# Attention: the read's scale folded into the value's norm, reads formed in turned layout, turns staggered over more ticks, another order on ScalarE

## The chip, the cores and the metric

One core of a Trainium2 chip runs the whole program. The metric is the device time of one launch in microseconds, all phases included. Everything is float32.

## The reference

```python
h = tok_ref(x, ...)                       # Fourier operator on images: 128 images x 64 rows x 64
h = concatenate([h, txt], axis=1)         # 128 x 96 x 64
h = h + attn_ref(layernorm(h), E, Dx, Dy)
h = h + ffn_ref(layernorm(h), ...)        # shared and routed experts

def attn step(x_state, rho, v_prev):      # scanned over the 96 tokens of each batch row
    x_t = 0.97 * x_state + relu(v_prev @ Dx.T)
    x_t = x_t / sum(abs(x_t))             # n = 256
    a_star = einsum('bdn,bn->bd', rho, x_t)            # the read
    y_t = relu(ln(a_star) @ Dy.T) * relu(x_t)
    v_star = ln(y_t @ E.T)                             # the value
    rho = 0.97 * rho + ln(v_prev)[:, :, None] * x_t[:, None, :]
    # ln(x) = (x - mean) * rsqrt(var + 1e-5), over d = 64
```

## The kernel before

The image operator takes the first two thirds of the launch; then come the token phases: norm, update, decay, attention, gate and expert. The attention phase takes 16 steps of 8 batch rows. In each, PE multiplies the state with itself (`scores`), DVE applies the decay, PE forms the read (96 tokens x 8 x 64), DVE norms it, PE turns it, ACT copies it out, PE multiplies it with Dy, DVE gates it, and PE multiplies it with E to the value; the value is normed, added to the residual, that row is normed again, turned and multiplied with the router's weights. The steps are software-pipelined in `ticks`: in tick k the read of step k, the value of step k-1 and the row of step k-2 share one pass of mean, variance, square root and reciprocal on 96x24 statistics. Semaphores order the engines; PE's product for the value waits for all four gated outputs of its tick, and the first turn waits for the norm of the read.

Of the kernel before, what the change touches and what calls it, by code (L numbers as in the profile page):

```python
# [12 lines left out]
P = 128  # L13
# [1344 lines left out]
def token_norm_phase(nc, sems, W, h_img, txt, d, le_dram):  # L1358
# [5 lines left out]
    with ExitStack() as ctx:  # L1364
# [3 lines left out]
        rawy = ctx.enter_context(nc.sbuf_tensor("t_rawy", [P, 2, D], F32))  # L1368
# [5 lines left out]
        def _(eng):  # L1374
# [5 lines left out]
            eng.dma_start(rawy[:, :, :], d["Dy"].rearrange("(q p) d -> p q d", p=P)).then_inc(s.w_in, 16)  # L1380
# [9 lines left out]
        def _(pe):  # L1390
            pe.wait_ge(s.w_in, 64)
# [21 lines left out]
        def _(dve):  # L1413
            ve = nc.vector
            c = Chain(dve, s.step)
            c.then(ve.memset(W["ones"][:, :], 1.0))
            dve.wait_ge(s.pe_step, 1)
            c.then(ve.tensor_copy(W["DxT"][:, :], ps[:, 0:2, :].rearrange("p q n -> p (q n)")))
            c.then(ve.tensor_copy(W["DyT"][:, :], ps[0:D, 2:4, :].rearrange("p q n -> p (q n)")))
# [213 lines left out]

def attention_phase(nc, sems, W, h_img, txt, coef, le_dram, e2t_dram):
# [11 lines left out]
    NORM = 8  # L1646
    with ExitStack() as ctx:
# [7 lines left out]
        la = sb("la", [T, NB, D])  # L1655
        lat = sb("lat", [D, CT])
        y = sb("y", [P, 2, CT])
        vn = sb("vn", [T, NB, D])
        e2 = sb("e2", [T, NB, D])
        e2t = sb("e2t", [D, 2, CT])  # L1660
# [3 lines left out]
        ps_s = [ctx.enter_context(nc.psum_tensor(f"at_ps{b}", [T, CH], F32)) for b in range(2)]  # L1664
        ps_a = ctx.enter_context(nc.psum_tensor("at_pa", [T, CH], F32))
        ps_t = [ctx.enter_context(nc.psum_tensor(f"at_pt{b}", [T, CH], F32)) for b in range(2)]
# [6 lines left out]
        def valid(step):  # L1673
            return not isinstance(step, int) or 0 <= step < n

        @block.sync
        def _(eng):
# [3 lines left out]
            def body(k, par, r):  # L1681
# [7 lines left out]
                j = k - 2  # L1689
                if valid(j):  # L1690
                    at_least(eng, s.uo_ready, j - 1)
                    eng.nop(nofuse=True)
                    at_least(eng, s.pw_done, 2 * (j - 1))
                    eng.nop(nofuse=True)
                    eng.dma_start(hb[0:S, par], hv[j]).then_inc(h_in[par], 16)
                    eng.dma_start(hb[S:T, par], tv[j]).then_inc(h_in[par], 16)
# [4 lines left out]
        def _(pool):  # L1701
# [9 lines left out]
            def body(k, par, r):  # L1711
                j = k - 2
                if valid(j):
                    pool.wait_ge(s.step, NORM * (k + 1))
                    at_least(pool, s.tt_done, 2 * j)
                    gp.tensor_tensor(e2[:, :, :], hb[:, par], spread_over(w[:, par, 0, ROW], D), ALU.subtract)\
                        .then_inc(s.pw_done, 1)
                    pool.wait_ge(s.pw_done, 2 * j + 1)
                    gp.tensor_tensor(e2[:, :, :], e2[:, :, :], spread_over(w[:, par, 5, ROW], D), ALU.mult)\
                        .then_inc(s.pw_done, 1)  # L1720
                j = k - 1
                if valid(j):

                    pool.wait_ge(h_in[1 - par], 32 * (r + par))
                    pool.wait_ge(s.hq_done, 2 * j + 2)
                    gp.tensor_tensor(hb[:, 1 - par], hb[:, 1 - par], vn[:, :, :], ALU.add).then_inc(s.hq_ready, 1)
                if valid(k + 2):
                    scale(k + 2, par, r + 1)
# [6 lines left out]
        def _(act):  # L1735
            def body(k, par, r):
                act.wait_ge(s.aggr, k + 1)
                nc.scalar.activation(w[:, par, 4], w[:, par, 3], ACT.Sqrt).then_inc(s.act_step, 1)
                if valid(k):

                    at_least(act, s.mix_done, 4 * k)
                    for q in range(2):
                        act.wait_ge(s.t2_done, 2 * k + q + 1)
                        nc.scalar.copy(lat[:, HT * q:HT * q + HT], ps_t[q][0:D, 0:HT]).then_inc(s.a2_ready, 1)
                j = k - 2
                if valid(j):
                    act.wait_ge(s.hq_ready, j + 1)
                    nc.scalar.copy(W["h2"][:, bass.ds(NB * j, NB), :], hb[:, par]).then_inc(s.uo_ready, 1)
                    at_least(act, e_out[par], 16 * (r - 1))
                    for q in range(2):  # L1750
                        act.wait_ge(s.tt_done, 2 * j + q + 1)
                        nc.scalar.copy(e2t[:, par, HT * q:HT * q + HT], ps_t[q][0:D, 0:HT]).then_inc(s.t_ready, 1)
                    act.wait_ge(s.t_ready, 2 * j + 2)
                    act.dma_start(e2t_dram[:, bass.ds(CT * j, CT)], e2t[:, par, :]).then_inc(e_out[par], 16)
                    act.wait_ge(s.um_done, j + 1)
                    nc.scalar.copy(W["gate"][:, bass.ds(NB * j, NB), :], logits.rearrange("p (b e) -> p b e", b=NB))\
                        .then_inc(s.sp_ready, 1)

            ticks(act, n, body)
            act.wait_ge(s.u_out0, 8 * n)  # L1760
            act.wait_ge(s.u_out1, 8 * n)

        @block.vector
        def _(dve):
            ve = nc.vector

            def stats(src, cols):
                for b in range(NB):
                    ve.bn_stats(st[:, cols.start + b, :], src[:, b, :]).then_inc(s.st_done, 1)

            def stats_count(k):
                if isinstance(k, int) and (k == 0 or k >= n):
                    return NB if k == 0 else 3 * NB * n - NB * (n + 1 - k)
                return 3 * NB * k

            def norm(src, out, par, cols, sem, j):
                ve.tensor_tensor(out[:, :, :], src, spread_over(w[:, par, 0, cols], D), ALU.subtract).then_inc(sem, 1)
                dve.wait_ge(sem, 2 * j + 1)
                ve.tensor_tensor(out[:, :, :], out[:, :, :], spread_over(w[:, par, 5, cols], D), ALU.mult)\
                    .then_inc(sem, 1)  # L1780

            def scan(j, par):

                for q in range(2):
                    dve.wait_ge(s.a_ready, 2 * j + q + 1)
                    at_least(dve, s.ix_done, j - 1)
# [3 lines left out]
            def decay_scores(j):  # L1790
                decay = W["decay"][:, :].rearrange("s (o t) -> s o t", o=1).broadcast_to([T, 4, T])
                for q in range(2):
                    dve.wait_ge(s.fy_done, 2 * j + q + 1)
                    ve.tensor_tensor(sc[:, HT * q:HT * q + HT].rearrange("s (b t) -> s b t", b=4),
                                     ps_s[q][:, 0:HT].rearrange("s (b t) -> s b t", b=4), decay, ALU.mult)\
                        .then_inc(s.s_ready, 1)

            def outputs(k, par, q):

                for hh in range(2):  # L1800
                    cols = slice(HT * hh, HT * hh + HT)
                    dve.wait_ge(s.mix_done, 4 * k + 2 * q + hh + 1)
                    ve.scalar_tensor_tensor(out=y[:, q, cols], in0=ps_y[hh][:, 0:HT], scalar=0.0,
                                            in1=x[:, par, q, cols], op0=ALU.max, op1=ALU.mult).then_inc(s.mix_low, 1)

            def body(k, par, r):
                if valid(k - 2):
                    dve.wait_ge(s.hq_ready, k - 1)
                    stats(hb[:, par], ROW)
                if valid(k):  # L1810
                    dve.wait_ge(s.fx_done, k + 1)
                    stats(ps_a[:, :].rearrange("t (b d) -> t b d", b=NB), READ)
                if valid(k - 1):
                    dve.wait_ge(s.ix_done, k)
                    stats(ps_v[:, :].rearrange("t (b d) -> t b d", b=NB), VALUE)
                dve.wait_ge(s.st_done, stats_count(k))
                at_least(dve, s.pw_done, 2 * (k - 3))
                c = Chain(dve, s.step, NORM * k)
                norm_statistics(nc, c, st, w[:, par])
                dve.sem_inc(s.aggr, 1)  # L1820
                dve.wait_ge(s.act_step, k + 1)
                c.then(ve.reciprocal(w[:, par, 5], w[:, par, 4]))
                assert c.n == NORM
                if valid(k):
                    norm(ps_a[:, :].rearrange("t (b d) -> t b d", b=NB), la, par, READ, s.vt_ready, k)
                if valid(k + 1):
                    scan(k + 1, 1 - par)
                j = k - 1
                if valid(j):
                    at_least(dve, s.hq_ready, j)  # L1830
# [443 lines left out]
```

## Time and profile before

| | us |
|---|---|
| time, median of 3 (lowest to highest) | 2938.12 (2926.35 to 2938.52) |
| time of the profiled execution | 2931.59 |
| its span | 2929.8 |
| PE matmul busy in the span | 2402.7 (82%) |
| DVE busy | 1992.7 (68%) |
| ACT busy | 971.0 (33%) |
| POOL busy | 576.3 (20%) |
| first and last square root of the attention phase, start | 2069.11, 2404.63 |
| DVE busy, 2200 to 2250 us | 33.97 |
| ACT busy, 2200 to 2250 us | 6.33 |
| POOL busy, 2200 to 2250 us | 25.76 |

Busy is time in which an engine executes; the rest of the span it waits. The shares are averages over very different phases. The square root on ACT runs once in each tick, so the distance of its starts is the length of a tick.

### The profile page before, as it was taken

What the parts mean: (1) busy time and instruction counts of PE and PEld (TensorE: products, weight loads), DVE (VectorE), ACT (ScalarE), POOL (GpSimd) and SP (SyncE); (2) the same over time, 40 slices, a digit from 0 to 9 for tenths busy, and PEclk for the clock granted to TensorE, in tenths of its full rate; (3) what the DMA queues carried; (4) which work ended last, traced back from release to release, by engine and by line L of the source; (5) the groups of instructions that cost most, each with busy time, mean ns of one, the idle gap of its engine ahead of it and who ended that gap; (6) DMA issues with size and microseconds to landing.
All of it is one profiled execution on the core that took longest, in us unless ns stands there. A gap on an engine that the chain in (4) does not pass through costs nothing. (4 is left out here: it accounts for less than half of the span.)

```text
span 2929.8 us, 190550 instructions
## 1 busy us (share of the span) xinstructions
PE 2402.7 (82%) x88014; PEld 1495.1 (51%) x88014; DVE 1992.7 (68%) x3154; ACT 971.0 (33%) x1524; POOL 576.3 (20%) x651
## 2 busy tenths in 40 slices
PE   5799999879999988899999758325678773899999
PEld 3466666546666654566666412112566661444444
DVE  6588888657888866688888600173666756577776
ACT  4333333343333325233333400011011110577776
POOL 1043412103342210244321000000345530000000
PEclk9799999989999998999999879758677766999999
DMA  3267666438999962799998479720222210878886
GB/s 81 69 159 175 166 161 164 119 99 279 323 320 317 308 198 79 256 324 324 314 315 260 151 247 428 206 68 21 69 63 70 61 23 17 135 140 139 142 140 110
DMA packets 252490, 515.67 MB, mean 176 GB/s; under 512 B 77263, under 2 KB 124687, under 8 KB 231503
## 3 DMA queue, kind: packets, MB, share of 16 engines
q1 hardware_dynamic: 245800, 505.23, 61.0%
q10 hardware_dynamic: 6519, 8.12, 1.3%
q8 instruction: 113, 1.85, 0.3%
q14 instruction: 58, 0.48, 0.0%
HBM read 298.47 MB, written 214.78 MB: 175 GB/s over the span
## 5 line engine op out<-in xcount | busy, mean ns | idle before, releaser
L906 ACT ACTIVATE p_v<-p_ps,k_scale_bias 128x1024 f32<-128x1024 f32 x384 | 441.8, 1200 | 887.5 <-PE p_ps L777 868.6
L887 POOL COPY k_xm<-p_sp 64x288 f32<-64x288 f32 x372 | 260.6, 700 | 1179.1 <-DVE p_sp L310 1162.9
L300 DVE STREAM_TRANSPOSE p_vt<-p_v 128x1024 f32<-128x1024 f32 x384 | 451.2, 1213 | 6.9 <-ACT p_v L906 6.9
L777 PEld LDWEIGHTS p_ps<-k_idfty,p_t 32*64 32x64 f32 x24576 | 291.9, 135 | 181.4 <-issue 181.4
L2129 DVE TENSOR_TENSOR x_ht<-x_ht,x_mask 128x384 f32<-128x384 f32 x512 | 262.2, 555 | 141.8 <-ACT x_ht L2100 102.0
L2100 ACT ACTIVATE x_ht<-x_ph,w_b 128x384 f32<-128x384 f32 x576 | 303.3, 578 | 135.0 <-PE x_ph L2152 135.0
L777 PE MATMUL p_ps<-k_idfty,p_t 32*64 32x64 f32 x24576 | 319.5, 236 | 15.1 <-issue 15.1
L305 DVE STREAM_TRANSPOSE p_at<-p_ps 128x1024 f32<-128x1024 f32 x192 | 228.5, 1229 | 151.9 <-PE p_ps L278 151.9
L786 PEld LDWEIGHTS p_ps<-p_vt 128*32 128x32 f32 x24576 | 219.7, 109 | 98.1 <-issue 98.1
L2168 PE MATMUL x_pe<-x_ht,w_w 64*64 64x384 f32 x2304 | 242.2, 486 | 13.1 <-DVE x_ht L2129 9.5
L278 PE MATMUL p_ps<-p_vt,k_dfty 32*32 32x512 f32 x6144 | 232.2, 620 | 20.5 <-DVE p_vt L300 15.3
L2152 PE MATMUL x_ph<-x_et,w_w 64*64 64x384 f32 x2304 | 243.6, 491 | 6.3 <-DMA x_et<-expert_inputs 6.3
L765 DVE STREAM_TRANSPOSE p_t<-p_ps 128x1024 f32<-128x1024 f32 x192 | 225.7, 1212 | 28.1 <-PE p_ps L758 27.9
L786 PE MATMUL p_ps<-p_vt 128*32 128x32 f32 x24576 | 231.3, 199 | 15.7 <-issue 15.6
L289 PE MATMUL p_ps<-p_at,k_dftx 32*64 32x192 f32 x6144 | 157.5, 335 | 37.3 <-DVE p_at L305 32.3
L758 PE MATMUL p_ps<-p_yt,k_idftx 64*32 64x192 f32 x6336 | 161.6, 341 | 18.1 <-DVE p_yt L799 10.2
L1012 PE MATMUL p_ps<-p_v,k_wbd 32*32 32x512 f32 x4096 | 154.5, 609 | 4.8 <-issue 4.0
L289 PEld LDWEIGHTS p_ps<-p_at,k_dftx 32*64 32x64 f32 x6144 | 123.4, 133 | 51.7 <-issue 51.1
L2168 PEld LDWEIGHTS x_pe<-x_ht,w_w 64*64 64x64 f32 x2304 | 90.4, 134 | 113.8 <-issue 109.0
L799 DVE STREAM_TRANSPOSE p_yt<-k_xm 128x768 f32<-128x768 f32 x96 | 146.7, 1528 | 0.0
L1709 POOL TENSOR_TENSOR w_x<-w_x,at_cf 128x768 f32 (+1 forms) x32 | 60.0, 1895 | 433.6 <-DMA at_cf<-state_coefficients 433.6
L758 PEld LDWEIGHTS p_ps<-p_yt,k_idftx 64*32 64x32 f32 x6336 | 115.8, 110 | 52.9 <-issue 45.9
(311 smaller groups left out, 2802.5 us busy)
## 6 DMA issues: line engine op xcount, KB each, us to landing
field<-p_v SPq DMA_DIRECT2D x768, 256.0 KB, 5.2
p_v<-field SPq DMA_DIRECT2D x128, 1024.0 KB
x_mask<-expert_weights SPq DMA_DIRECT2D x32, 1536.0 KB, 14.6
l_v<-field SPq DMA_DIRECT2D x16, 2048.0 KB, 26.2
k_xm<-field SPq DMA_DIRECT2D x12, 2048.0 KB, 28.9
at_cf<-state_coefficients SPq DMA_DIRECT2D x32, 384.0 KB
k_mixw<-field SPq DMA_DIRECT2D x4, 2048.0 KB, 26.7
k_mixw<-in_L_tok_fw_dram SPq DMA_DIRECT2D x48, 144.0 KB, 3.7
```

Of the source, the lines that this page charges most:

```text
L278: ins = nc.tensor.matmul(ps[C * g:C * g + C, a, :], K["dfty"][rows, t, :], rhs, start=(t == 0), stop=(t == 1))
L289: ins = nc.tensor.matmul(ps[64 * j:64 * j + 64, g, 0:6 * C], K["dftx"][rows, s, t, :], at[rows, s, :, 16 * t + 6 * j:16 * t + 6 * j + 6], ...
L300: return nc.vector.transpose(cols(vt), cols(px.rearrange("p (g m) -> p g m", g=G)))
L758: ins = nc.tensor.matmul(ps[C * g:C * g + C, 2 * s + j, 192 * t:192 * t + 192], K["idftx"][rows, t, C * s:C * s + C], yt[rows, :, g, :], s ...
L777: ins = nc.tensor.matmul(ps[64 * a1:64 * a1 + 64, g, col:col + S], lines, K["idfty"][rows, :], start=False, stop=True, skip_group_check=True)
L786: ins = nc.tensor.matmul(ps[C * (k % 4):C * (k % 4) + C, :], block, block, start=(k < 4), stop=(k >= P - 4))
L887: nc.gpsimd.tensor_copy(view[64 * k:64 * k + 64, :, j, :, G * i:G * i + G], sp[64 * j:64 * j + 64, :, :, 16 * k:16 * k + M1].rearrange("p ...
L906: nc.scalar.activation(field[:, 2 * q:2 * q + 2, CH * half:CH * half + CH], ps[:, e, 2 * q:2 * q + 2, :], ACT.Relu, bias=bias, scale=scale ...
L2100: nc.scalar.activation(ht[:, j % 6, :], ps_h[(2 * par + j) % 4][:, 0:CT], ACT.Gelu, bias=b1[:, j // 2, j % 2:j % 2 + 1]).then_inc(s.a_read ...
L2129: ve.tensor_tensor(h, h, mask[:, par, j // 2 - 1, :], ALU.mult).then_inc(s.t_ready, 1)
L2152: ins = nc.tensor.matmul(ps_h[(2 * par + 2 * e + half) % 4][D * c:D * c + D, 0:CT], w1[rows, e, at:at + D], et[rows, par, :], start=True, ...
L2168: ins = nc.tensor.matmul(ps_e[D * half:D * half + D, par, c, 0:CT], w2[rows, e, half, :], ht[rows, (2 * e + half) % 6, :], start=(e == 0), ...
```

## The change

The mean over d is taken out of Dy once, in the norm phase, and the read goes to Dy without its own norm; a scale of a whole row passes through relu and the product, so it is undone by the value's norm, whose eps becomes EPS times (variance + EPS) of the read. The read is computed twice on PE: in the old form, for its statistics alone, and in turned form, two batch rows on the two halves of the partitions (`ps_l`). Its turn is dropped. The value is copied from PSUM on ACT, and ACT applies the norms of value and row, 8 activations each with scale and bias; DVE's two norms (subtract, multiply) and POOL's norm of the row go. A tick's outputs of q = 0 come ahead of the statistics, those of q = 1 behind; the scan runs two steps ahead; the row's turn and logits come one tick later, so there are 19 ticks in place of 18, six of them unrolled in front of the loop in place of four. Long runs of deleted lines, which stand in the kernel above, are left out of the diff.

```diff
-def norm_statistics(nc, chain, st, w):
+def norm_statistics(nc, chain, st, w, eps):
...
-    chain.then(ve.tensor_scalar(w[:, 2], w[:, 2], 1.0 / S, EPS, ALU.mult, ALU.add))
+    chain.then(ve.scalar_tensor_tensor(out=w[:, 2], in0=w[:, 2], scalar=1.0 / S, in1=eps, op0=ALU.mult, op1=ALU.add))
...
-            eng.dma_start(rawy[:, :, :], d["Dy"].rearrange("(q p) d -> p q d", p=P)).then_inc(s.w_in, 16)
+                eng.dma_start(rawy[:, :, side], d["Dy"].rearrange("(q p) d -> p q d", p=P)).then_inc(s.w_in, 16)
...
-                nc.tensor.transpose(ps[0:D, 2 + q, :], rawy[:, q, :], W["eye"][:, :])
+                nc.tensor.transpose(ps[:, 2 + q, :], rawy[:, q].rearrange("p h d -> p (h d)"), W["eye"][:, :])
...
+            rows = rawy[:, :, :, :].rearrange("p q h d -> p (q h) d")
+            dve.wait_ge(s.w_in, 80)
+            c.then(ve.tensor_reduce(rowy[:, :], rows, AX.X, ALU.add))
+            c.then(ve.tensor_scalar(rowy[:, :], rowy[:, :], 1.0 / D, None, ALU.mult))
+            c.then(ve.tensor_tensor(rows, rows, spread_over(rowy[:, :], D), ALU.subtract))
+            dve.sem_inc(s.wq_ready, 1)
...
+HEAD = 6
-    for k in range(4):
+    for k in range(HEAD):
         body(k, k % 2, k // 2)
-    if n > 6:
-        with eng.Fori(2, n // 2 - 1) as m:
+    if n > HEAD + 2:
+        with eng.Fori(HEAD // 2, n // 2 - 1) as m:
             body(2 * m, 0, m)
             body(2 * m + 1, 1, m)
-    for k in range(max(4, n - 2), n + 2):
+    for k in range(max(HEAD, n - 2), n + 3):
         body(k, k % 2, k // 2)
...
-    NORM = 8
+    NORM = 10
...
-        logits = ps_t[1][:, HT:HT + 8 * NB]
+        logits = [t[0:T, HT:HT + 4 * 8] for t in (ps_t, ps_l)]
...
+        def every_second(t, h):
+            return t.rearrange("p (i h t) -> p h i t", h=2, t=T)[:, h]
...
+                if valid(k + 2):
+                    scale(k + 2, par, r + 1)
                 j = k - 1
                 if valid(j):
-
                     pool.wait_ge(h_in[1 - par], 32 * (r + par))
...
+                    pool.wait_ge(s.hq_done, j + 1)
+                    gp.tensor_tensor(hb[:, 1 - par], hb[:, 1 - par], vr[:, :, :], ALU.add).then_inc(s.hq_ready, 1)
...
+            def normed(out, src, par, cols, sem):
+                for b in range(NB):
+                    at = cols.start + b
+                    ins = nc.scalar.activation(out[:, b, :], src[:, b, :], ACT.Identity, bias=w[:, par, 1, at:at + 1], scale=w[:, par, 5, at:at + 1])
+                ins.then_inc(sem, 1)
+
             def body(k, par, r):
                 act.wait_ge(s.aggr, k + 1)
                 nc.scalar.activation(w[:, par, 4], w[:, par, 3], ACT.Sqrt).then_inc(s.act_step, 1)
+                if valid(k + 1):
+                    act.wait_ge(s.t2_done, k + 2)
+                    nc.scalar.copy(lat[:, 1 - par, :], ps_l[:, 0:HT]).then_inc(s.a2_ready, 1)
+                j = k - 1
+                if valid(j):
+                    act.wait_ge(s.wq_ready, k + 1)
+                    normed(vr, vr, par, VALUE, s.hq_done)
+                j = k - 3
+                if valid(j):
+                    act.wait_ge(s.tt_done, j + 1)
+                    at_least(act, e_out[1 - par], 32 * (r - 2 + par))
+                    nc.scalar.copy(e2t[:, 1 - par, :], ps_t[:, 0:HT]).then_inc(s.t_ready, 1)
                 if valid(k):
...
+                    act.wait_ge(s.ix_done, k + 1)
+                    at_least(act, s.hq_ready, k)
+                    nc.scalar.copy(vr[:, :, :].rearrange("t b d -> t (b d)"), ps_v[:, :]).then_inc(s.yo_ready, 1)
+                if valid(j):
+                    act.wait_ge(s.t_ready, j + 1)
+                    for h in range(2):
+                        act.dma_start(e2t_dram[:, bass.ds(CT * j + HT * h, HT)], e2t[D * h:D * h + D, 1 - par, :]).then_inc(e_out[1 - par], 16)
                 j = k - 2
                 if valid(j):
+                    act.wait_ge(s.wq_ready, k + 1)
+                    normed(e2, hb[:, par], par, ROW, s.pw_done)
+                j = k - 3
+                if valid(j):
+                    act.wait_ge(s.um_done, j + 1)
+                    for h in range(2):
+                        nc.scalar.copy(W["gate"][:, bass.ds(NB * j + 4 * h, 4), :], logits[h].rearrange("p (b e) -> p b e", b=4))\
+                            .then_inc(s.sp_ready, 1)
+                j = k - 1
+                if valid(j):
                     act.wait_ge(s.hq_ready, j + 1)
...
+                    nc.scalar.copy(W["h2"][:, bass.ds(NB * j, NB), :], hb[:, 1 - par]).then_inc(s.uo_ready, 1)
+
...
+            def decay_scores(j, q):
                 decay = W["decay"][:, :].rearrange("s (o t) -> s o t", o=1).broadcast_to([T, 4, T])
...
+                dve.wait_ge(s.fy_done, 2 * j + q + 1)
+                at_least(dve, s.fx_done, j)
+                ve.tensor_tensor(sc[:, HT * q:HT * q + HT].rearrange("s (b t) -> s b t", b=4),
+                                 ps_s[q][0:T, 0:HT].rearrange("s (b t) -> s b t", b=4), decay, ALU.mult)\
+                    .then_inc(s.s_ready, 1)
 
             def outputs(k, par, q):
...
+                at_least(dve, s.ix_done, k)
+                for h in range(2):
+                    dve.wait_ge(s.mix_done, 4 * k + 2 * q + h + 1)
+                    ve.scalar_tensor_tensor(out=every_second(y[:, q, :], h), in0=(ps_y, ps_s)[q][h][:, 0:HT].rearrange("p (i t) -> p i t", t=T),
+                                            scalar=0.0, in1=every_second(x[:, par, q, :], h), op0=ALU.max, op1=ALU.mult).then_inc(s.mix_low, 1)
 
             def body(k, par, r):
+                if valid(k):
+                    dve.wait_ge(s.fx_done, k + 1)
+                    stats(ps_a[:, :].rearrange("t (b d) -> t b d", b=NB), READ, s.vt_ready)
                 if valid(k - 2):
                     dve.wait_ge(s.hq_ready, k - 1)
...
+                    stats(hb[:, par], ROW, s.st_done)
                 if valid(k - 1):
...
+                    dve.wait_ge(s.yo_ready, k)
+                    stats(vr, VALUE, s.st_done)
                 if valid(k + 1):
...
+                    decay_scores(k + 1, 0)
                 if valid(k):
                     outputs(k, par, 0)
                 if valid(k + 1):
-                    decay_scores(k + 1)
+                    decay_scores(k + 1, 1)
+                at_least(dve, s.hq_done, k - 2)
+                at_least(dve, s.pw_done, k - 3)
+                if valid(k):
+                    dve.wait_ge(s.vt_ready, NB * (k + 1))
+                at_least(dve, s.st_done, min(NB * (2 * k - 1), 2 * NB * n) if isinstance(k, int) else NB * (2 * k - 1))
+                c = Chain(dve, s.step, NORM * k)
+                norm_statistics(nc, c, st, w[:, par], eps[:, :])
+                dve.sem_inc(s.aggr, 1)
+                c.then(ve.tensor_scalar(eps[:, VALUE], w[:, par, 3, READ], EPS, None, ALU.mult))
+                dve.wait_ge(s.act_step, k + 1)
+                c.then(ve.reciprocal(w[:, par, 5], w[:, par, 4]))
+                c.then(ve.scalar_tensor_tensor(out=w[:, par, 1], in0=w[:, par, 0], scalar=-1.0, in1=w[:, par, 5], op0=ALU.mult, op1=ALU.mult))
+                dve.sem_inc(s.wq_ready, 1)
+                assert c.n == NORM
                 if valid(k):
                     outputs(k, par, 1)
+                if valid(k + 2):
+                    scan(k + 2, par)
 
...
             def scores(j, par):
                 pe.wait_ge(s.bn_done, 2 * j + 2)
+                at_least(pe, s.mix_low, 4 * (j - 1))
                 at_least(pe, s.s_ready, 2 * j)
+                pe.nop(nofuse=True)
                 for q in range(2):
                     for b in range(4):
                         t = HT * q + T * b
                         for half in range(2):
                             xb = x[:, par, half, t:t + T]
-                            ins = nc.tensor.matmul(ps_s[q][:, T * b:T * b + T], xb, xb, start=(half == 0), stop=(half == 1))
+                            ins = nc.tensor.matmul(ps_s[q][0:T, T * b:T * b + T], xb, xb, start=(half == 0), stop=(half == 1))
                     ins.then_inc(s.fy_done, 1)
 
-            def reads(j, par, r):
-                pe.wait_ge(s.s_ready, 2 * j + 2)
+            def reads(j, par, r, between):
                 pe.wait_ge(le_in[par], 16 * r + 16)
...
+                at_least(pe, s.a2_ready, j)
+                at_least(pe, s.sp_ready, 2 * (j - 4))
+                at_least(pe, s.vt_ready, NB * j)
+                for q in range(2):
+                    pe.wait_ge(s.s_ready, 2 * j + q + 1)
+                    pe.nop(nofuse=True)
+                    for b in range(4 * q, 4 * q + 4):
+                        h, i = b % 2, b // 2
+                        ins = nc.tensor.matmul(ps_l[D * h:D * h + D, T * i:T * i + T], le[:, par, b, :], sc[:, T * b:T * b + T],
+                                               start=True, stop=True)
+                    if q == 1:
+                        ins.then_inc(s.t2_done, 1)
+                    for b in range(4 * q, 4 * q + 4):
+                        ins = nc.tensor.matmul(ps_a[:, D * b:D * b + D], sc[:, T * b:T * b + T], le[:, par, b, :], start=True, stop=True)
+                    if q == 0:
+                        between()
                 ins.then_inc(s.fx_done, 1)
 
+            def rows_out(k, par, q):
+                for h in range(2):
+                    rows = slice(D * h, D * h + D)
+                    nc.tensor.matmul((ps_y, ps_s)[q][h][:, 0:HT], W["DyT"][rows, P * q:P * q + P], lat[rows, par, :], start=True, stop=True)\
+                        .then_inc(s.mix_done, 1)
+
             def body(k, par, r):
-                j = k - 2
+                j = k - 3
                 if valid(k):
-                    pe.wait_ge(s.vt_ready, 2 * k + 2)
-                    at_least(pe, s.t_ready, 2 * (k - 2))
+                    pe.wait_ge(s.a2_ready, k + 1)
+                    at_least(pe, s.mix_low, 4 * (k - 1) + 2)
                     pe.nop(nofuse=True)
...
+                    rows_out(k, par, 0)
                 if valid(k + 1):
+                    def second():
+                        if valid(k):
+                            pe.wait_ge(s.s_ready, 2 * (k + 2))
+                            pe.nop(nofuse=True)
+                            rows_out(k, par, 1)
+
                     scores(k + 1, 1 - par)
...
+                    reads(k + 1, 1 - par, r + par, second)
+                elif valid(k):
+                    pe.wait_ge(s.s_ready, 2 * n)
+                    pe.nop(nofuse=True)
+                    rows_out(k, par, 1)
                 if valid(j):
...
+                    pe.wait_ge(s.pw_done, j + 1)
+                    at_least(pe, s.t_ready, j)
+                    at_least(pe, s.sp_ready, 2 * j)
                     pe.nop(nofuse=True)
...
+                    for i in range(4):
+                        for h in range(2):
+                            ins = nc.tensor.matmul(ps_t[D * h:D * h + D, T * i:T * i + T], e2[:, 4 * h + i, :], W["eye"][0:T, 0:T],
+                                                   start=True, stop=True)
+                    ins.then_inc(s.tt_done, 1)
                 if valid(k):
                     pe.wait_ge(s.mix_low, 4 * k + 4)
-                    at_least(pe, s.hq_done, 2 * k - 1)
+                    at_least(pe, s.yo_ready, k)
+                    pe.nop(nofuse=True)
                     for b in range(NB):
                         for q in range(2):
                             ins = nc.tensor.matmul(ps_v[:, D * b:D * b + D], y[:, q, T * b:T * b + T], W["ET"][:, q, :],
                                                    start=(q == 0), stop=(q == 1))
                     ins.then_inc(s.ix_done, 1)
                 if valid(j):
...
+                    pe.wait_ge(s.t_ready, j + 1)
+                    if valid(k + 1):
+                        pe.wait_ge(s.a2_ready, k + 2)
+                    pe.nop(nofuse=True)
+                    for i in range(4):
+                        for h in range(2):
+                            rows = slice(D * h, D * h + D)
+                            ins = nc.tensor.matmul(logits[h][:, 8 * i:8 * i + 8], e2t[rows, 1 - par, T * i:T * i + T], W["Wr"][rows, :],
+                                                   start=True, stop=True)
                     ins.then_inc(s.um_done, 1)
 
```

## Rows read from the trace of the kernel before

**Rows 1.** Timeline of ScalarE: start, duration; the square roots of two neighbouring ticks.

```profile
2214.16 0.22 ACT L1738 ACTIVATE at_w<-at_w 96x24 f32<-96x24 f32 x1 [1.11 <-DVEq L1820]
2234.65 0.22 ACT L1738 ACTIVATE at_w<-at_w 96x24 f32<-96x24 f32 x1 [1.13 <-DVEq L1820]
```

**Rows 2.** Windows, 2200 to 2250 us: each engine's busy time, granted clock, DMA.

```profile
2200.00:2250.00 50.00, 42.04 (x309) 34.52 (x308) 33.97 (x107) 6.33 (x16) 25.76 (x14) 0.76 0.28 75
```

**Rows 3.** Groups by line, 1950 to 2350 us (14 ticks of attention).

```profile
L1884 PE MATMUL at_py<-at_lat,w_DyT 64*128 64x384 f32 x56 | 40.9, 883 | 0.0
...
L1891 PE MATMUL at_py<-at_lat,w_DyT 64*128 64x384 f32 x56 | 21.8, 509 | 0.0
L1870 PE MATMUL at_pa<-at_le,at_sc 96*96 96x64 f32 x224 | 21.2, 247 | 0.6 <-DVE at_sc L1794 0.6
L1851 PE MATMUL at_pt<-w_eye,at_la 96*64 96x96 f32 x112 | 20.5, 364 | 58.8 <-DVE at_la L1779 58.8
...
L1779 DVE TENSOR_TENSOR at_la<-at_la,at_w 96x512 f32<-96x512 f32 x14 | 12.8, 914 | 0.5
```

More of the change, by code:

```diff
@@ L1390, in _ @@
         def _(pe):
-            pe.wait_ge(s.w_in, 64)
+            pe.wait_ge(s.w_in, 80)
+            pe.wait_ge(s.wq_ready, 1)
             for q in range(2):
@@ L1663, in attention_phase @@
         w = sb("w", [T, 2, 6, 3 * NB])
-        ps_s = [ctx.enter_context(nc.psum_tensor(f"at_ps{b}", [T, CH], F32)) for b in range(2)]
+        eps = sb("eps", [T, 3 * NB])
+        ps_s = [ctx.enter_context(nc.psum_tensor(f"at_ps{b}", [P, CH], F32)) for b in range(2)]
         ps_a = ctx.enter_context(nc.psum_tensor("at_pa", [T, CH], F32))
-        ps_t = [ctx.enter_context(nc.psum_tensor(f"at_pt{b}", [T, CH], F32)) for b in range(2)]
+        ps_l = ctx.enter_context(nc.psum_tensor("at_pl", [P, CH], F32))
+        ps_t = ctx.enter_context(nc.psum_tensor("at_pt", [P, CH], F32))
         ps_y = [ctx.enter_context(nc.psum_tensor(f"at_py{b}", [P, CH], F32)) for b in range(2)]
         ps_v = ctx.enter_context(nc.psum_tensor("at_pv", [T, CH], F32))
-        logits = ps_t[1][:, HT:HT + 8 * NB]
+        logits = [t[0:T, HT:HT + 4 * 8] for t in (ps_t, ps_l)]
         cf_in, h_in, le_in, e_out = [s.u_in0, s.u_in1], [s.y_in0, s.y_in1], [s.sp_out0, s.sp_out1], [s.u_out0, s.u_out1]
@@ L1750, in body @@
[L1750 to L1757, printed above, removed]
+                    act.wait_ge(s.wq_ready, k + 1)
@@ L1759, in _ @@
+            act.wait_ge(s.t2_done, 1)
+            nc.scalar.copy(lat[:, 0, :], ps_l[:, 0:HT]).then_inc(s.a2_ready, 1)
             ticks(act, n, body)
-            act.wait_ge(s.u_out0, 8 * n)
-            act.wait_ge(s.u_out1, 8 * n)
+            act.wait_ge(s.u_out0, 16 * n)
+            act.wait_ge(s.u_out1, 16 * n)
         @block.vector
@@ L1765, in _, with stats @@
             ve = nc.vector
-            def stats(src, cols):
+            def stats(src, cols, sem):
                 for b in range(NB):
[L1769 to L1780, printed above, removed]
+                    ve.bn_stats(st[:, cols.start + b, :], src[:, b, :]).then_inc(sem, 1)
             def scan(j, par):
@@ L1813, in body @@
                 if valid(k - 1):
[L1814 to L1822, printed above, removed]
@@ L1823, in body @@
-                assert c.n == NORM
-                if valid(k):
-                    norm(ps_a[:, :].rearrange("t (b d) -> t b d", b=NB), la, par, READ, s.vt_ready, k)
-                if valid(k + 1):
[L1827 to L1830, printed above, removed]
-                    norm(ps_v[:, :].rearrange("t (b d) -> t b d", b=NB), vn, par, VALUE, s.hq_done, j)
+                    dve.wait_ge(s.yo_ready, k)
@@ L1847, in _ @@
         def _(pe):
-            def transposes(src, done):
-                for q in range(2):
-                    for b in range(4):
-                        ins = nc.tensor.transpose(ps_t[q][0:D, T * b:T * b + T], src[:, 4 * q + b, :], W["eye"][0:T, 0:T])
-                    ins.then_inc(done, 1)
             def scores(j, par):
                 pe.wait_ge(s.bn_done, 2 * j + 2)
+                at_least(pe, s.mix_low, 4 * (j - 1))
                 at_least(pe, s.s_ready, 2 * j)
+                pe.nop(nofuse=True)
                 for q in range(2):
@@ L1879, in body @@
                     pe.nop(nofuse=True)
-                    transposes(la, s.t2_done)
-                    for hh in range(2):
-                        pe.wait_ge(s.a2_ready, 2 * k + hh + 1)
-                        at_least(pe, s.mix_low, 4 * k + hh - 1)
-                        nc.tensor.matmul(ps_y[hh][:, 0:HT], W["DyT"][:, 0:P], lat[:, HT * hh:HT * hh + HT],
-                                         start=True, stop=True).then_inc(s.mix_done, 1)
-                if valid(k + 1):
-                    scores(k + 1, 1 - par)
@@ L1888, in body @@
-                if valid(k):
-                    for hh in range(2):
-                        pe.wait_ge(s.mix_low, 4 * k + hh + 1)
-                        nc.tensor.matmul(ps_y[hh][:, 0:HT], W["DyT"][:, P:2 * P], lat[:, HT * hh:HT * hh + HT],
-                                         start=True, stop=True).then_inc(s.mix_done, 1)
-                if valid(j):
-                    pe.wait_ge(s.pw_done, 2 * j + 2)
-                    if valid(k):
-                        pe.wait_ge(s.a2_ready, 2 * k + 2)
-                    else:
-                        at_least(pe, s.t_ready, 2 * j)
-                    at_least(pe, s.sp_ready, j)
-                    pe.nop(nofuse=True)
-                    transposes(e2, s.tt_done)
@@ L1912, in body @@
                 if valid(j):
-                    pe.wait_ge(s.t_ready, 2 * j + 2)
-                    for b in range(NB):
-                        ins = nc.tensor.matmul(logits[:, 8 * b:8 * b + 8], e2t[:, par, T * b:T * b + T], W["Wr"][:, :],
-                                               start=True, stop=True)
+                    pe.wait_ge(s.t_ready, j + 1)
[7 more added lines that the diff above has]
+                                                   start=True, stop=True)
                     ins.then_inc(s.um_done, 1)
             scores(0, 0)
-            reads(0, 0, 0)
+            reads(0, 0, 0, lambda: None)
             ticks(pe, n, body)
@@ L2218, in _ @@
         def _(eng):
-            eng.dma_start(W["Wr"][:, :], d["Wr"]).then_inc(sems.const_in, 16)
+            for half in range(2):
+                eng.dma_start(W["Wr"][D * half:D * half + D, :], d["Wr"]).then_inc(sems.const_in, 16)
             eng.dma_start(W["eye"][:, :], d["eye"]).then_inc(sems.const_in, 16)
-            eng.wait_ge(sems.const_in, 32)
+            eng.wait_ge(sems.const_in, 48)
     end_phase(nc, sems)
     with ExitStack() as c:
-        for name, shape in (("DxT", [P, 2 * P]), ("DyT", [D, 2 * P]), ("ET", [P, 2, D]), ("decay", [T, T]), ("ones", [P, 32])):
+        for name, shape in (("DxT", [P, 2 * P]), ("DyT", [P, 2 * P]), ("ET", [P, 2, D]), ("decay", [T, T]), ("ones", [P, 32])):
             W[name] = sb(name, shape, c)
```

72 lines of the change are left out of this document (18 added, 54 removed).

## The prediction

> Only the attention phase changes materially. One tick lasts 2234.65 - 2214.16 = 20.5 us [rows 1], and sixteen full ticks repeat. PE is busy 42.04 of 50 us there, DVE 33.97 [rows 2]: scaled to a tick, PE 17.2 us and DVE 13.9. So the tick is PE's work plus about 3.3 us in which PE waits, nearly all of it for the normed read: 58.8 us over 14 ticks, 4.2 us each, ahead of the turn [rows 3]. The statistics chain stands between one tick's read and everything PE may do next.
>
> The change feeds the read to PE without its norm, so that wait goes. The chain still stands ahead of the second outputs, but scores, reads and the row's turn lie beside it. PE's own work: minus the read's turn, 20.5 / 14 = 1.5 us; plus a turned read about as dear as the old one, 21.2 / 14 = 1.5 us; and the first product with Dy, now 40.9 / 14 = 2.9 us at a clock that has just been idle, should come near its twin's 21.8 / 14 = 1.6 us, because PE no longer stops before it [rows 3]. That gives 17.2 - 1.5 + 1.5 - 1.3 = 15.9 us. DVE drops four norm operations, the one on the read alone 12.8 / 14 = 0.9 us, and adds two tiny ones, so it stays below PE [rows 3]. Some 0.3 to 0.8 us of new hand-overs (outputs to the value's product, value copy to statistics) leave a tick of about 16.4 us: 4.1 us less, over 16 ticks 66 us. The additional tick at the end and the second scan in front cost some 5 to 8 us, while the slimmer draining ticks give a little back. Net gain about 62 us.
>
> The strongest way to the other side: the in-order queues close a new ring (outputs, value's product, ACT's copy, statistics, chain, outputs) with ACT's sixteen small activations in it, the tick stays at 20.5 us, and the extra tick makes it 2945 us.
>
> I expect 2876 us, with 2850 to 2905 as the range; chances 0.93 faster, 0.04 within 0.5%, 0.03 slower.

## The result, and the profile after

| | before | after |
|---|---|---|
| time, median | 2936.67 us (4 runs, 2926.35 to 2938.52) | 2834.75 us (4 runs, 2831.94 to 2844.13) |
| ratio | | 0.966 (95% interval 0.9634 to 0.9685) |
| span of the profiled execution | 2929.8 | 2842.0 |
| norm phase's load of Dx to the decay phase's scan | 147.8 us | 149.1 us |
| decay phase's scan to the gate phase's exponential (the attention phase, in the main) | 380.8 us | 274.2 us |
| tick, mean of seven settled ones | 20.51 us | 12.61 us |
| PE matmul busy, a tick | 16.54 | 11.67 |
| DVE busy, a tick | 14.39 | 11.37 |
| granted clock in them | 0.75 | 1.00 |

The launch is 102 us shorter at the medians. The attention phase lost 106.6 us. The profiled spans differ by 88 us only, because in that execution the image operator ended 10.9 us later than in the one of before and the gate and expert phases took 6.6 us longer, both in code that the change doesn't touch; with the 1.3 us between norm phase and decay phase, 10.9 + 6.6 + 1.3 - 106.6 = -87.8.

Two neighbouring square roots of ScalarE after the change (timeline: start, duration), to be held against [rows 1]:

```profile
2174.80 0.22 ACT L1749 ACTIVATE at_w<-at_w 96x24 f32<-96x24 f32 x1 [1.10 <-DVEq L1845]
...
2187.25 0.22 ACT L1749 ACTIVATE at_w<-at_w 96x24 f32<-96x24 f32 x1 [0.85 <-DVEq L1845]
```

The tick between them is 2187.25 - 2174.80 = 12.45 us, where it was 20.49. The windows of seven settled ticks, before and after (length; busy time of PE, PEld, DVE, ACT, POOL; granted clock; DMA share; GB/s):

```profile
2173.00:2316.60 143.60, 115.78 (x840) 94.28 (x840) 100.73 (x308) 19.20 (x49) 73.22 (x35) 0.75 0.25 67
```

```profile
2187.25:2275.52 88.27, 81.71 (x958) 69.17 (x957) 79.59 (x294) 54.08 (x162) 34.80 (x19) 1.00 0.37 99
```

PE stood idle for (143.60 - 115.78) / 7 = 3.97 us of a tick and now for (88.27 - 81.71) / 7 = 0.94; its busy time fell by 4.87 us, and the clock is the full one. DVE is busy for 79.59 / 88.27 = 90% of a tick, PE for 93%: both are close to the bound. The groups of after (2190 to 2275 us, not quite seven ticks) that answer to [rows 3]:

```profile
L1879 PE MATMUL at_ps<-at_x 128*96 128x96 f32 x224 | 20.7, 250 | 0.0
...
L1897 PE MATMUL at_pa<-at_le,at_sc 96*96 96x64 f32 x100 | 11.2, 254 | 0.0
...
L1892 PE MATMUL at_pl<-at_sc,at_le 96*64 96x96 f32 x104 | 7.2, 257 | 6.6 <-ACT w_gate L1778 3.1 <-DVE at_sc L1811 2.6 <-issue 0.8
...
L1905 PE MATMUL at_py<-at_lat,w_DyT 64*128 64x384 f32 x28 | 6.3, 525 | 0.0
...
L1935 PE MATMUL at_pt<-w_eye,at_e 96*64 96x96 f32 x110 | 6.0, 252 | 0.0
...
L1905 PE MATMUL at_ps<-at_lat,w_DyT 64*128 64x384 f32 x24 | 5.5, 535 | 0.0
```

A product with Dy of two times 384 columns (four instructions) now runs its two halves together:

```profile
2174.81 0.92 PE L1905 MATMUL at_ps<-at_lat,w_DyT 64*128 64x384 f32 x4
```

It takes 0.92 us, where before the second product of the tick took 1.55 and the first one 2.9. The turned read is the group that writes at_pl; the read's own turn is gone (L1935 turns the row). Who waited for what in those seven ticks, before and then after (engine and tile, releaser, us in total, times, longest):

```profile
PEld at_pt L1851 <- issue: 32.0, 14, 4.1
PE at_pt L1851 <- DVE at_la L1779: 27.8, 7, 4.0
```

```profile
PE at_pl L1892 <- ACT w_gate L1778: 3.1, 3, 1.1
PE at_pl L1892 <- DVE at_sc L1811: 2.6, 3, 0.9
DVE at_y L1819 <- PE at_ps L1905: 2.0, 7, 0.4
DVE at_sc L1811 <- PE at_ps L1879: 1.8, 7, 0.3
...
PE at_pl L1892 <- issue: 0.8, 1, 0.8
```

PE's 27.8 us behind the read's norm are gone. What PE waits for now comes to under 1 us a tick, at the reads: for the decayed scores, and for the gate copy that frees a bank.

### The profile page after: what moved, and what is told of

Its sections match the earlier page's. It is cut to its first block and busy times, and to the rows that moved or that the text cites. A ratio compares the mean times of both kernels' runs of the same rounds, so it can differ in the third digit from the quotient of the medians.

```text
span 2842.0 us, 191312 instructions
## 1 busy us (share of the span) xinstructions
PE 2335.1 (82%) x88270; PEld 1448.0 (51%) x88270; DVE 1962.0 (69%) x3140; ACT 1050.2 (37%) x1781; POOL 504.2 (18%) x619
## 5 line engine op out<-in xcount | busy, mean ns | idle before, releaser
L2208 PE MATMUL x_pe<-x_ht,w_w 64*64 64x384 f32 x2304 | 249.2, 488 | 12.5 <-DVE x_ht L2169 8.8
L2192 PE MATMUL x_ph<-x_et,w_w 64*64 64x384 f32 x2304 | 250.3, 492 | 10.9 <-DMA x_et<-expert_inputs 6.3
L765 DVE STREAM_TRANSPOSE p_t<-p_ps 128x1024 f32<-128x1024 f32 x192 | 225.7, 1211 | 27.9 <-PE p_ps L758 27.7
L2192 PEld LDWEIGHTS x_ph<-x_et,w_w 64*64 64x64 f32 x2304 | 89.9, 135 | 100.5 <-issue 94.4
## 6 DMA issues: line engine op xcount, KB each, us to landing
k_mixw<-field SPq DMA_DIRECT2D x4, 2048.0 KB, 27.1
```

The lines of the kernel that those rows point to most:

```text
L2192: ins = nc.tensor.matmul(ps_h[(2 * par + 2 * e + half) % 4][D * c:D * c + D, 0:CT], w1[rows, e, at:at + D], et[rows, par, :], start=True, ...
L2208: ins = nc.tensor.matmul(ps_e[D * half:D * half + D, par, c, 0:CT], w2[rows, e, half, :], ht[rows, (2 * e + half) % 6, :], start=(e == 0), ...
```

## The experiments

Each is timed beside the kernel before.

**The wait put back.** The products with Dy wait for the statistics again; DVE runs decay and outputs behind the chain of small operations that makes the norm's factors, as it then must, for they need what PE does behind that wait. No work is added; the dropped norms, the row halves and ACT's share stay as they are after the change.

```diff
-                if valid(k + 1):
-                    decay_scores(k + 1, 0)
-                if valid(k):
-                    outputs(k, par, 0)
-                if valid(k + 1):
-                    decay_scores(k + 1, 1)
                 at_least(dve, s.hq_done, k - 2)
...
                 assert c.n == NORM
+                if valid(k + 1):
+                    decay_scores(k + 1, 0)
+                if valid(k):
+                    outputs(k, par, 0)
+                if valid(k + 1):
+                    decay_scores(k + 1, 1)
                 if valid(k):
                     outputs(k, par, 1)
...
                 if valid(k):
+                    pe.wait_ge(s.wq_ready, k + 1)
                     pe.wait_ge(s.a2_ready, k + 1)
```

> The kernel after the change, with one thing put back: the read's product with Dy waits for the statistics chain again, and DVE runs decay and outputs behind the chain. No operation is added. Theory A (the read's independence of its norm is what shortened the tick, and the clock followed): the chain, both products with Dy, scores, reads and the value's product stand in one line again, about 3.4 + 0.9 + 3.0 + 0.6 + 1.7 + 0.9 + 1.7 + 0.9 + 2.9 + 0.6 + 1.1 = 17.7 us from the trace after, so the tick goes from 12.6 to 17 to 19 us, the granted clock falls below 1.0, and the launch takes 2900 to 2930 us. Theory B (the work taken off DVE and POOL and the products on two row halves are what shortened it): the tick stays under 15 us and the launch under 2875 us.

Measured: 2928.56 us, ratio to the kernel before 0.9979 (0.996 to 0.9998). Its square roots, the windows of seven ticks, its waits and its groups:

```profile
2231.34 0.22 ACT L1749 ACTIVATE at_w<-at_w 96x24 f32<-96x24 f32 x1
...
2251.79 0.22 ACT L1749 ACTIVATE at_w<-at_w 96x24 f32<-96x24 f32 x1
```

```profile
2190.59:2333.67 143.08, 100.75 (x952) 84.41 (x952) 89.40 (x294) 54.09 (x161) 37.89 (x21) 0.75 0.25 68
```

```profile
PE at_py L1905 <- DVEq L1844: 42.6, 7, 6.3
DVE at_sc L1811 <- PE at_ps L1879: 37.5, 14, 4.8
...
DVE at_y L1819 <- PE at_ps L1905: 11.1, 7, 1.6
```

```profile
L1879 PE MATMUL at_ps<-at_x 128*96 128x96 f32 x224 | 34.4, 346 | 0.0
...
L1905 PE MATMUL at_py<-at_lat,w_DyT 64*128 64x384 f32 x28 | 11.6, 916 | 42.6 <-DVEq L1844 42.6
...
L1905 PE MATMUL at_ps<-at_lat,w_DyT 64*128 64x384 f32 x28 | 6.4, 535 | 0.0
```

The tick is 20.45 us, as long as before the change, with 13% less PE work in it. PE is idle (143.08 - 100.75) / 7 = 6.05 us of a tick and busy 14.39: against the kernel after, 5.1 us more of waiting and 2.7 us more of work, and the 2.7 are the low clock (scores 34.4 / 7 = 4.9 us in place of 3.0, the first product 11.6 / 7 = 1.7 in place of 0.9). Theory A holds, with a tick that is longer than its 17 to 19 us; theory B falls: all that the change takes off the engines, without the independence of the read, is worth 0.2%. But the wait put back is longer than the old one, 6.1 us a tick (42.6 us in seven) in place of 4.0, since the new order puts DVE's scan of 3.4 us ahead of the statistics and not behind the norm. So the 0.2% are what the rest of the change brings with a wait that is about 2 us a tick longer; what it would bring beside a wait of the old length no run shows.

**Filler ahead of the norm, in the kernel before.**

```diff
                 if valid(k):
+                    for _ in range(32):
+                        nc.tensor.transpose(ps_t[0][0:T, HT:HT + T], W["eye"][0:T, 0:T], W["eye"][0:T, 0:T])
                     pe.wait_ge(s.vt_ready, 2 * k + 2)
```

> The kernel before the change, with 32 turns of a constant on TensorE ahead of the wait for the normed read, into unused columns; they fill the 4 us in which PE stands idle and change nothing that is used. Theory A1 (the idle stretch costs the clock, and the low clock costs more than the idle stretch's neighbour, the first product with Dy): the granted clock goes from 0.75 to near 1.0, scores from 4.46 to 3.0 us a tick, the first product with Dy from 2.9 to 1.6, the read's turn from 1.5 to 0.9, together 3.4 us, less what the filler overruns; tick 17 to 18 us, launch 2885 to 2905 us. Rival A2 (scores are slow for another reason, and only the product right behind the wait suffers, as forecast): tick 19 to 20.5 us, launch 2915 to 2940 us.

Measured: 2934.76 us, ratio 0.9985 (0.9965 to 1.0004); tick 20.5 us. Windows of one microsecond of PE (length, busy, granted clock, DMA share, GB/s):

```profile
2230.50:2231.50 1.00, 0.00 (x1) 1.00 0.00 0
2231.50:2232.50 1.00, 0.72 (x8) 1.00 0.00 0
2232.50:2233.50 1.00, 0.69 (x4) 0.88 0.00 0
2233.50:2234.50 1.00, 1.00 (x3) 0.50 0.00 0
...
2236.50:2237.50 1.00, 1.00 (x9) 0.50 0.10 23
...
2240.50:2241.50 1.00, 1.00 (x4) 1.00 0.97 307
```

The filler took 2.8 us of the 4, and PE still stood idle for over a microsecond ahead of the turn. The clock held for the turn (0.8 us, from 1.5) and fell behind it instead, over most of the first product (2.6 us, from 2.9) and scores (5.1 us, from 4.4). The time is the one that A2 named, but the run moved the low stretch and did not remove it, so it decides nothing between A1 and A2.

**Filler in three places of a tick, in the kernel before.** The filler writes into unused partitions of a PSUM tile that is made taller for it.

```diff
...
+            def filler(count):
+                for _ in range(count):
+                    nc.tensor.matmul(ps_t[0][96:P, HT:HT + T], W["eye"][0:T, 0:32], W["eye"][0:T, 0:T], start=True, stop=True)
...
                 if valid(k):
+                    filler(46)
                     pe.wait_ge(s.vt_ready, 2 * k + 2)
...
                     for hh in range(2):
+                        filler(8 - 4 * hh)
                         pe.wait_ge(s.a2_ready, 2 * k + hh + 1)
...
                 if valid(k + 1):
+                    filler(14)
                     scores(k + 1, 1 - par)
```

> The kernel before the change, with constant products on TensorE, 32 columns wide, into unused partitions, in all three places where PE stood idle in a tick: 46 ahead of the wait for the normed read, 8 and 4 ahead of the two halves of the first product with Dy, 14 ahead of scores. Nothing used is changed. In the run with 32 turns ahead of the norm alone the clock still fell to 0.5, now over scores (5.1 us), and the tick stayed at 20.5 us. Theory A1 (the low clock is a cost of its own, which follows any idle stretch of PE): the granted clock stays at 1.0, the read's turn, the first product and scores take 0.9, 1.6 and 3.0 us in place of 1.5, 2.9 and 4.5, and the tick is 17 to 18 us, launch 2880 to 2905 us; then some 3 us a tick of the gain of the change is the clock's. Rival A2 (the clock falls whatever PE does there, or the filler costs as much as it gives): tick 20 us or more, launch 2925 to 2945 us.

Measured: 3011.18 us, ratio 1.0282 (1.0238 to 1.0326). The filler overran its gaps by far, its settled ticks were 25.4 to 27.1 us. So its launch time says nothing on A1; what the run gives is PE's own work at the full clock, in four ticks:

```profile
2348.89:2450.66 101.77, 101.77 (x1057) 90.53 (x1056) 58.16 (x176) 10.57 (x28) 38.31 (x18) 1.00 0.13 35
```

Of these 101.77 us 50.42 are filler; the kernel's own matmuls are the sum of their lines, 55.7 us, 13.9 a tick, where the same matmuls took 17.1 a tick in the kernel before. (Lines overlap a little, so their sum is above the busy time, which was 16.5 there.)

**The same filler, less of it**: counts 20, 4 and 2, 5 in place of 46, 8 and 4, 14.

> The kernel before the change with the same filler products, fewer of them: 20 ahead of the wait for the normed read, 4 and 2 ahead of the two halves of the first product with Dy, 5 ahead of scores. In the longer form the clock held at 1.0 and PE's own work fell from 17.1 to 13.9 us a tick, but the filler overran its gaps and the tick was 25.5 us. One filler product took 0.2 us there, so these fill the gaps of 4.0, 0.8, 0.3 and 1.1 us about once. Theory A1 (the low clock behind the wait costs some 3 us a tick by itself): granted clock near 1.0, tick 17 to 18.5 us, launch 2885 to 2915 us. Rival A2 (the clock falls all the same or the time is not given back): tick 20 us or more, launch 2925 us or more.

Measured: 2928.4 us, ratio 0.9971 (0.9954 to 0.9989). Two square roots, then the windows of eight ticks and of the one behind them:

```profile
2239.70 0.22 ACT L1738 ACTIVATE at_w<-at_w 96x24 f32<-96x24 f32 x1 [1.13 <-DVEq L1820]
...
2259.05 0.22 ACT L1738 ACTIVATE at_w<-at_w 96x24 f32<-96x24 f32 x1 [1.11 <-DVEq L1820]
```

```profile
2143.09:2297.66 154.57, 150.05 (x1451) 127.24 (x1450) 115.08 (x352) 21.15 (x56) 83.74 (x40) 1.00 0.26 72
2297.66:2324.33 26.67, 26.67 (x193) 22.13 (x192) 14.54 (x44) 2.75 (x8) 10.45 (x5) 0.71 0.19 52
```

With the clock at 1.00 PE's own work is again 13.9 us a tick, 3.2 less than before, but the tick is 19.3 us, 1.2 less than before: neither A1's 17 to 18.5 nor A2's 20. The filler ahead of the norm did no harm: PE still waited 0.6 us a tick for the norm behind it. The filler behind the norm did, for in the kernel before PE had no idle time there: the 27.8 us ahead of the turn were all that it had in seven ticks. The rows of one tick, with DVE's scan, which scores need:

```profile
2241.95 3.39 DVE L1787 TENSOR_TENSOR_SCAN at_x<-at_cf,w_x 128x768 f32<-128x768 f32 x2
...
2243.02 0.85 PE L1856 MATMUL at_pt<-w_eye 96*32 96x96 f32 x8
...
2244.64 0.52 PE L1856 MATMUL at_pt<-w_eye 96*32 96x96 f32 x4
...
2245.93 1.01 PE L1856 MATMUL at_pt<-w_eye 96*32 96x96 f32 x10
```

The scan was done at 2245.3, and without these 2.4 us of filler PE could have begun scores then; it began them at 2246.9. In all eight ticks they start 1.5 us behind the scan's end. So the 1.2 us are what the clock gives less what the filler costs. An estimate from these rows is at most 1.2 + 1.5 = 2.7 us for the clock alone, a tick of about 17.8 us and so in A1's range, if the clock held without that filler, which was not run. Three ticks fell out of line: two early ones took 22.9 and 22.2 us at a granted clock of 0.78 and 0.85, one in the middle 26.7 us at 0.71, so the launch shows only 0.3%. What the low clock costs by itself lies between 1.2 and some 2.7 us a tick; the runs don't say it more closely.

**Both row halves of TensorE from one half, in the kernel after.** The reads and rows of the upper half are left out of the result; the number of instructions is the same.

```diff
-                    rows = slice(D * h, D * h + D)
+                    rows = slice(0, D)
                     nc.tensor.matmul((ps_y, ps_s)[q][h][:, 0:HT], W["DyT"][rows, P * q:P * q + P], lat[rows, par, :], start=True, stop=True)\
...
-                            rows = slice(D * h, D * h + D)
+                            rows = slice(0, D)
                             ins = nc.tensor.matmul(logits[h][:, 8 * i:8 * i + 8], e2t[rows, 1 - par, T * i:T * i + T], W["Wr"][rows, :],
```

> The kernel after the change, with both products with Dy and the logits of a pair taken from the lower 64 partitions alone (the upper half's reads and rows are left out of the result); same number of instructions. Theory C (the two row halves of TensorE overlap, and PE still bounds the tick): the four instructions of a product go from 0.92 to about 1.55 us, the logits from 0.85 to 1.5, together 1.9 us more of PE a tick; tick 14.0 to 14.5 us, launch about 2855 to 2865 us. Rival D (DVE bounds the tick after the change): PE has about 0.9 us of waits to give, so the tick grows by 0.3 to 1.0 us, launch 2838 to 2850 us. If the halves don't overlap at all: no difference.

Measured: 2844.87 us, ratio 0.9683 (0.9644 to 0.9723), by the medians 10 us above the kernel after; the two intervals overlap. Three ticks in its windows, then the four behind them; and PE's groups in the first three:

```profile
2160.73:2201.35 40.62, 40.52 (x410) 33.59 (x409) 34.18 (x126) 23.18 (x70) 17.32 (x9) 1.00 0.40 102
2201.35:2266.56 65.21, 65.21 (x546) 53.70 (x545) 45.89 (x168) 30.89 (x92) 23.00 (x12) 0.82 0.31 85
```

```profile
L1905 PE MATMUL at_ps<-at_lat,w_DyT 64*128 64x384 f32 x14 | 5.5, 505 | 0.0
...
L1905 PE MATMUL at_py<-at_lat,w_DyT 64*128 64x384 f32 x12 | 4.6, 503 | 0.0
L1955 PE MATMUL at_pt<-w_Wr,at_e2t 64*96 64x8 f32 x24 | 3.8, 229 | 0.0
L1955 PE MATMUL at_pl<-w_Wr,at_e2t 64*96 64x8 f32 x24 | 3.7, 226 | 0.0
```

The two products took 9.16 us in three ticks, 3.05 each tick in place of 12.76 / 7 = 1.82, the logits 4.57 / 3 = 1.52 in place of 0.85. So the halves do overlap, and that is worth 1.9 us of PE a tick. At full clock the tick grew by 0.9 us only, to 13.5, because PE had 0.94 us of waits to give: rival D's size. PE is then never idle (40.52 of 40.62) and bounds the tick. What else bounds the tick of the kernel after is not shown; DVE, busy for 90% of it, is the likeliest. The launch time is no clean measure of the halves, since four of the ticks ran at a lower clock.

**Four more DVE operations behind the scan, in the kernel after.**

```diff
...
                 if valid(k + 2):
                     scan(k + 2, par)
+                for i in range(4):
+                    c.then(ve.tensor_tensor(pad[:, 1], pad[:, 0], spread_over(W["ones"][0:T, 0:NB], D), ALU.mult))
```

> The kernel after the change, with four more DVE operations of the form of the dropped norms (96x512 multiplied by a spread factor, on a tile that nothing reads) behind the scan of each tick, about 2.7 to 3.1 us. Theory D (DVE bounds the tick after the change: 11.4 us of work in 12.6): the tick grows by 2.5 to 3.1 us to 15.1 to 15.7, launch 2876 to 2892 us. Theory C (PE bounds it, and DVE has over a microsecond of slack): the tick grows by less than 1.8 us, launch under 2865 us.

Measured: 2920.38 us, ratio 0.9959 (0.9941 to 0.9978); 19.8 us a tick where theory D said 15.1 to 15.7 and theory C less than 14.4. Its windows of six ticks, and the operations of one tick on DVE, behind its outputs, and on POOL (timelines):

```profile
2185.64:2304.72 119.08, 93.89 (x808) 80.42 (x808) 111.13 (x276) 46.36 (x139) 31.02 (x18) 0.76 0.26 70
```

```profile
2207.69 3.41 DVE L1805 TENSOR_TENSOR_SCAN at_x<-at_cf,w_x 128x768 f32<-128x768 f32 x2
2211.02 5.22 DVE L1857 TENSOR_TENSOR at_pad<-at_pad,w_ones 96x512 f32<-96x512 f32 x1
```

```profile
2210.01 2.15 POOL L1734 TENSOR_TENSOR at_h<-at_h,at_vr 96x512 f32<-96x512 f32 x1 [15.74 <-ACT at_vr L1745]
2212.12 3.57 POOL L1725 TENSOR_TENSOR w_x<-w_x,at_cf 128x768 f32 x2
```

The rows show the two scans and the first of the four added operations. Three of the four take 0.69 us, the first takes 5.22: it began while POOL was at work and ended 0.5 us after POOL. The added work is 2.7 us and the stall 4.5, together the 7.2 us of the tick. So the run shows that DVE's time is on the tick's ring (it was busy 93% of it, PE 79% at a clock of 0.76), but it can't say how much slack DVE had.

## Why the prediction was right in direction and too small

The forecast was 2876 us, with a range of 2850 to 2905; the launch took 2834.75, 102 us less than before instead of about 60.

**The main cause of the gain: the read no longer waits for its own norm.** That was forecast, and it is shown. In the kernel before, TensorE (PE) stood idle ahead of the normed read's turn for 27.8 us in seven ticks; after, for none. With a wait for the norm put back into the kernel after the change (the products with Dy wait for the statistics, decay and outputs come behind them, everything else stays), the launch took 2928.56 us and the tick 20.45 us, against 2834.75 and 12.61 without the wait and 20.51 before the change. All the rest of the change, the dropped norms on DVE and POOL, the dropped turn, the overlapping products, ACT's new share, brings 0.2% when that wait is there. The wait put back is 6.1 us a tick and the old one was 4.0, so this shows that the gain hangs on the wait, and not that the rest is worthless beside a wait of the old length.

**The step that failed: PE's own work, forecast at 15.9 us a tick, is 11.7.** The prediction took the busy time of before, 17.2 us, for work that would stay, exchanged the read's turn for a turned read of the same price, and sped up one product only. Two terms were mis-sized in the main.

- The clock. The forecast let the first product with Dy alone return to the full clock, 1.3 us. But the granted clock stood at 0.75 over the tick, and by windows of a microsecond in the kernel before it was 0.50 from one microsecond into the idle stretch until most of scores was done, 10 us later (length, PE busy, granted clock, DMA share, GB/s):

```profile
2233.50:2234.50 1.00, 0.00 (x0) 0.97 0.00 0
2234.50:2235.50 1.00, 0.00 (x0) 0.50 0.00 0
...
2243.50:2244.50 1.00, 1.00 (x8) 0.50 0.71 166
2244.50:2245.50 1.00, 1.00 (x13) 0.91 0.92 258
```

At the full clock the same matmuls of the old kernel take 13.9 us a tick (measured with filler between them) in place of 17.1: 3.2 us. The share of scores, 4.5 to 3.0 us, was left out. After the change scores take 20.7 us in seven ticks, 3.0 each.
- The row halves. The prediction priced the first product with Dy at its faster twin, 1.6 us, and left the second and the logits as they were. In the new form two products use 64 partitions each, one the lower and one the upper half, and overlap: the two together take 1.82 us a tick where the old ones took 3.4 at the full clock, and the logits 0.85 in place of 1.52. Put on one half again, they took 3.05 and 1.52. This is what the Trainium skill says in TensorE: Matmul & The Clock Gate, section "Part 3: Packing small matmuls — row/col tiling": matmuls on different row groups of the array run at the same time. The trace agrees: 0.92 us for four instructions that took 1.55. The turned read was priced at 1.5 us and took 7.71 / 7 = 1.1.

Counted up, scores give 1.5 us of the missing 4.2, the two products with Dy 1.35 (3.2 forecast, 1.8 measured), the logits 0.7, the turned read 0.4, less 0.3 for the read in its old form, which takes 1.8 in place of 1.5. The last 0.7 lay in the start of the sum: 17.2 was read from 50 us, which is 2.4 ticks; over seven whole ticks of before PE is busy for 16.5 us each.

**The waits.** The prediction left 0.3 to 0.8 us a tick for new hand-overs between engines; PE is idle for 0.94 us a tick. Nearly right.

**DVE below PE.** The prediction kept DVE's work below PE's, and that is only just true: 11.4 us busy in a tick of 12.6, PE 11.7. With products and logits put on one half of PE, 1.9 us more PE work, and the clock full, the tick grew by 0.9 us only; PE's idle time of 0.94 us took up the rest.

**The clock by itself.** Could the faster clock alone be the cause? Filler products that held the clock of the old kernel at 1.00 in its settled ticks shortened them from 20.5 to 19.3 us, and the launch by 0.3%. That understates the clock, since some of the filler lay behind the norm and held scores back by about 1.5 us a tick; with these the clock would be worth at most 2.7 us a tick (an estimate: 1.2 + 1.5). Either is well short of the 7.9 us that the change gave. Filler left the ring as it was, the chain in which each tick hangs on the last one: value, statistics, norm, turn, first product, scores. So the clock is a part of the gain, of 1.2 to some 2.7 us in 7.9, and in the old kernel it fell in the idle stretch that the wait made.

**The price of the longer pipeline.** Forecast at 5 to 8 us. The first square root comes 38.5 us behind the decay phase's scan in place of 32.7, and the eighteen intervals of square roots take 225.7 us, where sixteen settled ticks would be 202: three of the first four intervals run 16 to 18 us, two of them with a stall of 4.6 us of DVE behind POOL, and the last ones are short. Sixteen times the 7.9 us of a tick would have been 126 us; the attention phase gave 106.6. So start and end cost about 20 us more than before, a term that was sized too small by 12 to 15 us and hid a part of the other miss.

**The other side**, that a ring through ACT's sixteen small activations would keep the tick at 20.5 us, did not come true: the eight of the value take 2.76 us, and ACT waits for POOL's addition before its copy, 12.4 us in seven ticks, without DVE waiting for that copy.

## What to carry to other kernels

Read the granted clock in windows of a microsecond around a wait before pricing what the wait's removal gives: here PE stood idle for 4 us, and the low clock put another 3 us on the matmuls around it. Filler that is to hold the clock belongs where the engine really stands idle: a start that looks late in the rows of weight loads can lie behind a matmul that still runs, and filler there only delays what follows, here by 1.5 us. A scale that commutes through relu and a product can be undone in a later norm, and what makes that worth it is not the saved operation but that the consumer stops waiting for it. To see which of many edits carries a gain, put the dependency back and leave the work out, and look at how long the wait is that you have made: here it came out 2 us longer than the old one.

## What the runs showed that was not expected

**DVE and POOL stall each other for whole operations.** In the kernel after, in two of the early ticks the two scans of DVE took 8.0 us in place of 3.4. The durations of two such scans (min, median, max in ns, first and last start), and POOL's operations beside them:

```profile
L1804 DVE TENSOR_TENSOR_SCAN at_x<-at_cf,w_x x2: 1757/4055/6353, 2105.4 to 2107.0; 128x768 f32<-128x768 f32 x2
```

```profile
2106.99 1.26 POOL L1733 TENSOR_TENSOR at_h<-at_h,at_vr 96x512 f32<-96x512 f32 x1 [18.31 <-ACT at_vr L1744]
2108.21 3.56 POOL L1724 TENSOR_TENSOR w_x<-w_x,at_cf 128x768 f32<-128x768 f32 x2
```

The second scan began at 2107.0, as POOL did; POOL was done at 2111.77, and the scan ended 1.6 us later, about its normal length of 1.7. In the run with four more DVE operations each settled tick had one such stall of 4.5 us, by turns in the second scan and in the first added operation. The Trainium skill (SBUF — State Buffer, section "SBUF: two separate sides") calls the port pair that the two engines share an exclusive lock: an operation of DVE with two SBUF inputs, beside one of POOL that reads SBUF, holds it for the whole instruction, or POOL's does, whichever starts first, and the other blocks. The trace agrees that one of them blocks; but the scan sat out not one POOL operation but three in a row. In the settled ticks the scan comes first, and it is POOL's addition that is stretched, to 1.9 us from 1.27.

**The clock also falls without a wait.** With the products on one row half PE was busy for 65.21 of 65.21 us, and the granted clock was 0.82 there, after 1.00 in the 40 us before; the ticks went from 13.5 to between 15.1 and 16.8 us. In the old kernel with the shorter filler one tick of 26.7 us ran at 0.71, also with PE never idle. So an idle stretch is not the only thing ahead of a low clock; what else brings it was not tried.
